# A two-layer transformer block on one core: expert rows weighted where they are made, their sum taken in one VectorE operation, the second attention's VectorE and GpSimd programs rewritten, the setup block dissolved, one-hots laid out contiguously

## The chip, the core and the metric

The kernel runs on one core of a Trainium2 chip. The metric is the device time of one execution, in microseconds (us), of that core. Below, PE is the matrix engine (TensorE), DVE is VectorE, ACT is ScalarE, POOL is GpSimd and SP is SyncE, which issues DMAs.

## The reference

Eight thousand one hundred and ninety-two tokens (128 sequences of 64 tokens, width 128) go through four residual steps. `LN` is a layer norm without scale.

```python
x = x + attention0(LN(x), ctx, ctx)   # 16 heads of width 8, padding mask, biases on q, k, v, o
x = x + moe0(LN(x))                   # RMS norm, 32 experts, top 4 of them, clipped SwiGLU of width 128, biases
x = x + attention1(LN(x), ctx, ctx)   # the same sizes, rotary embedding on q and k, no mask
x = x + moe1(LN(x))                   # 8 experts, top 2, SwiGLU of width 352
```

In `moe0` the result of a token is the sum over its four experts of the expert's output times a softmax weight. All is float32.

## The kernel before

The tokens are 64 tiles of 128; X, the residual stream, stays on the chip. The program is a sequence of blocks. In each block every engine has a program of its own, and the engines wait for each other by semaphores.

- **Setup.** SP loads 35 constants, some of a few bytes, and then the 32 experts' weights (4096 KB for the first of two transfers). DVE casts constants and masks. The block ends before the first attention begins.
- **attention(0) and attention(1)** run over 32 iterations of two tiles each. Every engine's program is a function `body(i, on)` that issues the parts of several iterations at once: in the step of iteration i, PE computes the scores of i, the values of i-1, the projections of i+1 and the inputs of i+2. The first and the last iterations are written out, those between run in a loop of the engine. The order of calls in `body` is the order of the engine's work.
- **Slots.** For every token and chosen expert a one-hot row is written. PE multiplies it with triangular matrices (L1130, L1132), which gives the rank of the token among its expert's tokens; a running sum (L1053, DVE) gives the place of each expert's rows, and DVE turns both into slots. A second block (invert) turns the table round, so that every slot knows its token.
- **Experts0** runs 72 groups of four slot tiles. POOL gathers the tokens' rows (L1316), PE transposes them and multiplies by the two weights, ACT and DVE apply the SwiGLU (L1479 to L1486), DVE copies the result to `YE` (L1492), and SP stores it to `slot_results`.
- **attention(1)** first takes in the result of moe0. POOL gathers for the tokens of an iteration four rows for each of two tiles (`gather`, L408: eight indirect DMAs, in two halves of four). DVE multiplies each row by its weight and adds it to X (`combine`, L531: eight operations of 128x128), takes the statistics for the layer norm (`stats`, L493, L498) and normalises (L514). PE transposes (L853, L855), projects (L860, L861, the second of each two calls gives the rotated halves), and DVE applies cosine and sine (L588) and adds them (L599, `rope`). The heads are then spread into block-diagonal operands, by multiplying with head masks: two heads of four by POOL (L425), two by ACT (L663). PE computes scores (L778), DVE takes row maxima (L540), PE transposes these (L789), computes the scores transposed (L803) and subtracts the maxima (L815), ACT takes exponentials (L655), PE multiplies by the values (L834) and sums the denominators (L840), DVE divides (L580, L582), PE projects the output (L881, L885), and DVE adds it to X (L635). Then the rows are normalised for moe1 (POOL L441 to L446, ACT L698), stored, and the gate's logits are computed (PE L942, DVE L555), from which DVE takes the largest (L568, L572).
- **Slots and experts1** repeat this for 8 wide experts, 36 groups.

Within an iteration of attention(1) PE's order before is: values of i-1, projections, turned scores, rotated projection, values' projection, output of i-1, gate of i-2, inputs of i+2, scores of i+1.

Of the kernel before, what the change touches and what calls it, by code (L numbers as in the profile page):

```python
# [16 lines left out]
F32 = mybir.dt.float32  # L17
# [9 lines left out]
P = 128  # L27
# [14 lines left out]
GROUP = 4  # L42
FLAG = 65536
# [11 lines left out]
ARENA = 15904  # L55

# [38 lines left out]
def build(nc, a, out, ts, ys, bias_parts):  # L95

    with ExitStack() as ctx:
# [14 lines left out]
        wts = sb("wts", [P, TILES, K0])  # L112
# [3 lines left out]
        ident = sb("ident", [P, P])  # L116
        head_of = sb("head_of", [P, 4])
# [6 lines left out]
        cos = sb("cos", [P, S])  # L124
        sin = sb("sin", [P, S])
        ones_f = sb("ones_f", [P, 1])
        power = sb("power", [P, 4])
        max_to = sb("max_to", [P, 4 * S])
        den_of = sb("den_of", [P, 2 * 32])
# [4 lines left out]
        bias_t = sb("bias_t", [P, 9])  # L134
        bias_r = sb("bias_r", [P, 2, D])
        gate_w = sb("gate_w", [P, E0 + E1])
        gate_b = sb("gate_b", [P, E0])
# [29 lines left out]
        const_in = sem("const_in")  # L167
        b_in, b_moved = sem("b_in"), sem("b_moved")
        setup_dve = sem("setup_dve")
        setup_pool = sem("setup_pool")  # L170
        N_CONST = 35
        wide_t = carve(P)
        mask_u8 = arena[:, 256:256 + TILES * S // 4].bitcast(U8)
        seq_f = arena[:, 4096:4096 + P]
        sel_f = arena[:, 4352:4352 + 512]
        bo_f, bo_r = arena[:, 7168:7168 + 2 * D], arena[:, 7680:7680 + 2 * D]
        bo_p = [arena[:, at:at + D].bitcast(BF16) for at in (8192, 8448, 8704)]
# [3 lines left out]
        part_f, rest = (arena[0:E0, at:at + 3 * F0] for at in (5120, 5632))  # L181
        parts = [arena[0:E0, at:at + 3 * F0 // 2].bitcast(BF16) for at in (6144, 6400, 6656)]
        with nc.Block() as block:
            @block.scalar
            def _(act):
                act.dma_start(part_f[:, 0:2 * F0], a["b1_0"]).then_inc(b_in, 16)
                act.dma_start(part_f[:, 2 * F0:3 * F0], a["L0_ffn_b2"]).then_inc(b_in, 16)
                for n, moved in enumerate((1, 3, 4)):

                    act.wait_ge(b_moved, moved)  # L190
                    act.dma_start(bias_parts[n], parts[n]).then_inc(b_in, 16)
                act.wait_ge(b_in, 80)

            @block.sync
            def _(sp):
                row = lambda x: x.rearrange("(a n) -> a n", a=1).broadcast_to([P, D])
                col = lambda x: x.rearrange("(n a) -> n a", a=1)
                loads = [(ident[:], a["ident"]), (head_of[:], a["head_of"]), (wide_t, a["before"]),
                         (cos[:], a["cos"]), (sin[:], a["sin"]), (gate_w[:, 0:E0], a["gate0"]),
                         (gate_w[:, E0:E0 + E1], a["gate1"]),  # L200
                         (Wm[:].rearrange("p w d -> p (w d)").rearrange("p (w d) -> p w d", w=10), a["proj"]),
                         (gate_b[:], a["L0_ffn_gate_b"].rearrange("(a n) -> a n", a=1).broadcast_to([P, E0])),
                         (max_to[:], a["max_to"]), (den_of[:], a["den_of"]),
                         (sel_f, a["sel_of"])]
                for n, name in enumerate(("L0_xattn_bq", "L0_xattn_bk", "L1_xattn_bq", "L1_xattn_bk", "bqr", "bkr",
                                          "L0_xattn_bv", "L1_xattn_bv", "L0_ffn_norm_scale")):
                    loads.append((bias_t[:, n:n + 1], col(a[name])))
                for n, name in enumerate(("L0_xattn_bo", "L1_xattn_bo")):
                    loads.append((bias_r[:, n, :], row(a[name])))
                for r in range(UNITS):  # L210
                    rows = slice(32 * r, 32 * r + 2)
                    loads.append((mask_u8[rows].rearrange("b (i s) -> b i s", i=TILES),
                                  a["mask"].rearrange("(i b) s -> b i s", b=2)))
                    loads.append((mask_u8[32 * r + 4:32 * r + 8].rearrange("b (i w s) -> b i w s", w=2, s=S)[:, :, 0, :],
                                  a["mask"].rearrange("(i q) s -> q i s", q=4)))
                    loads.append((seq_f[rows], a["seq_of"]))
                assert len(loads) == N_CONST
                sp.wait_ge(mask_zero, 2)
                for dst, src in loads:
                    sp.dma_start(dst, src).then_inc(const_in, 16)  # L220

                sp.dma_start(W0a, a["w1_0"]).then_inc(expert_in, 16)
                sp.dma_start(W0b, a["w2_0"]).then_inc(expert_in, 16)

            @block.vector
            def _(dve):
                nc.vector.memset(arena[:, 256:256 + TILES * S // 4], 0.0).then_inc(mask_zero, 1)
                nc.vector.memset(seq_f, 0.0).then_inc(mask_zero, 1)
                nc.vector.memset(ones_b[:], 1.0)
                nc.vector.memset(ones_f[:], 1.0)  # L230
# [1517 lines left out]
```

## Time and profile before

| what | value |
|---|---|
| median of 3 runs | 2355.17 us (2353.69 to 2362.57) |
| profiled execution, its own time | 2349.72 us |
| its span, first to last instruction | 2348.2 us |
| mean granted PE clock | 0.844 of full speed |
| busy share of the span | PE 72%, DVE 51%, POOL 50%, ACT 34% |
| attention(0), iterations | 27 to 400 us |
| slots and invert | 400 to 520 us |
| experts0 | 520 to 1050 us |
| attention(1) | 1050 to 1748 us |
| slots and invert | 1748 to 1812 us |
| experts1 | 1812 to 2348 us |

The shares are means over stages with different limits. What an edit is worth has to be read in the stage that it touches, from what an engine waits for there and how long. In the rows further below a time in brackets is the engine's idle time just before the instruction, with what ended it; "issue" is idle time for which the profile shows nothing that was waited for.

### The profile page before, as it was taken

What the parts mean: (1) busy time and instruction counts of PE and PEld (TensorE: products, weight loads), DVE (VectorE), ACT (ScalarE), POOL (GpSimd) and SP (SyncE); (2) the same over time, 40 slices, a digit from 0 to 9 for tenths busy, and PEclk for the clock granted to TensorE, in tenths of its full rate; (3) what the DMA queues carried; (4) which work ended last, traced back from release to release, by engine and by line L of the source; (5) the groups of instructions that cost most, each with busy time, mean ns of one, the idle gap of its engine ahead of it and who ended that gap; (6) DMA issues with size and microseconds to landing.
All of it is one profiled execution on the core that took longest, in us unless ns stands there. A gap on an engine that the chain in (4) does not pass through costs nothing. (4 is left out here: it accounts for less than half of the span.)

```text
span 2348.2 us, 57991 instructions
## 1 busy us (share of the span) xinstructions
PE 1679.8 (72%) x21068; PEld 1212.9 (52%) x21071; DVE 1186.5 (51%) x3087; ACT 800.5 (34%) x1786; POOL 1180.2 (50%) x1598
## 2 busy tenths in 40 slices
PE   2999997575776787773777777777764199996770
PEld 1666664234665565652455445445542177775550
DVE  3777775862443343444666666666667022222332
ACT  1666663541222222221222322233334044442320
POOL 2666664015555555527556555655521733435536
PEclk9999998787888899885887788788875599997885
DMA  4111110002222222251311111111100212222222
GB/s 154 39 38 36 40 36 14 2 13 55 77 73 74 71 76 75 70 70 48 109 40 39 37 31 40 38 38 36 34 13 11 53 46 54 59 51 64 71 63 72
DMA packets 140657, 120.87 MB, mean 51 GB/s; under 512 B 21475, under 2 KB 126731, under 8 KB 140043
## 3 DMA queue, kind: packets, MB, share of 16 engines
q0 software_dynamic: 26112, 53.53, 9.9%
q1 hardware_dynamic: 114206, 65.84, 9.1%
q8 instruction: 69, 1.13, 0.2%
q14 instruction: 30, 0.25, 0.0%
q10 hardware_dynamic: 240, 0.12, 0.0%
HBM read 78.45 MB, written 40.97 MB: 51 GB/s over the span
## 5 line engine op out<-in xcount | busy, mean ns | idle before, releaser
L1316 POOL DMA_INDIRECT arena<-expert_rows,token_of_slot x432 | 413.7, 958 | 535.4 <-issue 269.0
L425 POOL TENSOR_TENSOR arena<-arena,head_of 128x1024 f32<-128x1024 f32 (+1 forms) x128 | 187.5, 1485 | 219.6 <-DVE arena L599 171.8
L408 POOL DMA_INDIRECT arena<-slot_results,arena x256 | 250.5, 978 | 92.8 <-issue 65.3
L1665 DVE TENSOR_TENSOR arena<-bank,arena 128x352 f32<-128x352 f32 x144 | 75.6, 525 | 356.2 <-ACT arena L1644 262.9
L1598 PE MATMUL bank<-W,arena 128*128 x576 | 209.7, 490 | 13.7 <-issue 12.7
L655 ACT ACTIVATE arena<-bank 128x512 f32<-128x512 f32 x256 | 132.2, 602 | 199.9 <-PE bank L815 181.5
L1612 PE MATMUL bank<-W,arena 128*128 (+1 forms) x864 | 134.2, 295 | 91.2 <-ACT arena L1651 69.3
L1612 PEld LDWEIGHTS bank<-W,arena 128*128 128x128 f32 (+1 forms) x864 | 122.6, 205 | 140.6 <-issue 135.2
L1272 POOL DMA_INDIRECT arena<-slot_results,slot x128 | 121.4, 948 | 124.5 <-DVE arena L1289 51.0
L1411 PE MATMUL bank<-W,arena 128*128 x576 | 180.9, 410 | 0.0
L1479 DVE TENSOR_SCALAR arena<-bank 128x256 f32<-128x256 f32 x144 | 60.9, 423 | 236.3 <-remote 128.7
L540 DVE TENSOR_REDUCE mx<-bank 128x8 f32<-128x512 f32 x256 | 158.5, 681 | 26.1 <-PE bank L778 16.1
L1444 PE MATMUL bank<-arena,ones_b 128*128 x288 | 69.9, 243 | 119.3 <-issue 65.1
L803 PE MATMUL bank<-arena 32*64 32x128 f32 x4096 | 118.3, 281 | 36.7 <-issue 36.4
L1446 PE MATMUL bank<-W,arena 128*128 x576 | 133.9, 358 | 0.0
L1598 PEld LDWEIGHTS bank<-W,arena 128*128 128x128 f32 x576 | 105.5, 204 | 49.9 <-issue 22.2
L834 PE MATMUL bank<-arena,Vp 128*32 128x64 f32 x4096 | 103.4, 253 | 22.7 <-issue 22.5
L803 PEld LDWEIGHTS bank<-arena 32*64 32x64 f32 x4096 | 83.2, 132 | 66.3 <-issue 64.0
L1644 ACT ACTIVATE arena<-bank 128x352 f32<-128x352 f32 x144 | 66.9, 464 | 139.6 <-PE bank L1598 85.8
L834 PEld LDWEIGHTS bank<-arena,Vp 128*32 128x32 f32 x4096 | 85.0, 129 | 57.0 <-issue 56.8
L1242 PE MATMUL bank<-arena 128*128 128x288 f16 (+1 forms) x384 | 86.1, 394 | 39.2 <-ACT arena L1227 21.4
L531 DVE SCALAR_TENSOR_TENSOR X<-arena,wts,X 128x128 f32 (+1 forms) x256 | 100.0, 431 | 27.3 <-DMA arena<-slot_results,arena 26.2
(191 smaller groups left out, 3648.8 us busy)
## 6 DMA issues: line engine op xcount, KB each, us to landing
slot_results<-arena SPq DMA_DIRECT2D x108, 256.0 KB
arena<-in_ctx SPq DMA_DIRECT2D x64, 128.0 KB
expert_rows<-arena SPq DMA_DIRECT2D x64, 128.0 KB
arena<-expert_rows,token_of_slot POOLq DMA_INDIRECT x432
W<-in_w SPq DMA_DIRECT2D x1, 4096.0 KB
X<-in_x SPq DMA_DIRECT2D x32, 128.0 KB, 2.2
arena<-slot_results,arena POOLq DMA_INDIRECT x256
out_x<-arena SPq DMA_DIRECT2D x32, 128.0 KB
```

The source lines that it names most:

```text
L408: nc.gpsimd.indirect_dma_start(out=gb[q][:, k * D:(k + 1) * D], out_offset=None, in_=ys, in_offset=bass.IndirectOffsetOnAxis(ap=gi[q][:, k ...
L425: nc.gpsimd.tensor_tensor(dst[i.par].rearrange("p (b j k) -> p b j k", b=4, j=4)[:, :, 0:n, :], src[i.par].rearrange("p (b k) -> p b k", b ...
L540: nc.vector.tensor_reduce(mx[:].rearrange("p (w c) -> p w c", w=2)[:, :, 32 * r:32 * r + 4], U_[r][:, :].rearrange("p (w j k) -> p w j k", ...
L655: nc.scalar.activation(Pt[r], U_[r][:, :], ACT.Exp, scale=SCALE).then_inc(s["probs"], 1)
L803: nc.tensor.matmul(U_[r][64 * u:64 * u + 64, 128 * sq:128 * sq + 128] .rearrange("p (j q) -> p j q", j=2), Kt[i.par][rows, 64 * sq:64 * sq ...
L834: nc.tensor.matmul(O_[32 * r:32 * r + 32, 64 * sq:64 * sq + 64], Vp[i.par][:, at:at + 32], Pt[r][:, 128 * sq + 64 * j:128 * sq + 64 * j + 64],
L1272: nc.gpsimd.indirect_dma_start(out=gb[q][:, at:at + D], out_offset=None, in_=ys, in_offset=bass.IndirectOffsetOnAxis(ap=slot[:, 2 * n + j, ...
L1316: nc.gpsimd.indirect_dma_start(out=XE[n % R][:, c * D:(c + 1) * D], out_offset=None, in_=ts, in_offset=bass.IndirectOffsetOnAxis(ap=token_ ...
L1411: last = nc.tensor.matmul(h, XT[i.par][:, c * P:(c + 1) * P], W0a[:, bass.ds(x_e, 1), :], start=False, stop=True, skip_group_check=True)
L1446: last = nc.tensor.matmul(y, AT[pv.par][:, c * P:(c + 1) * P], W0b[:, bass.ds(x_e, 1), :], start=False, stop=True, skip_group_check=True)
L1598: last = nc.tensor.matmul(H_[2 * r + u][:, 0:F1], XT[i.par][:, c * P:(c + 1) * P], W1a[:, bass.ds(x_e, 1), u * F1:(u + 1) * F1], start=Tru ...
L1612: last = nc.tensor.matmul(Y_[j.par][:, d * P:(d + 1) * P], AT[d % 2][0:f, k * P:(k + 1) * P], W1b[0:f, bass.ds(x_e, 1), k * P:(k + 1) * P] ...
```

## The change

Five edits.

1. The setup block is gone. Its work stands inside attention(0)'s programs: SP loads the first inputs, then two packed arrays of constants and eight masks, then the expert weights in quarters between further inputs; ACT's queue loads the projection weights and biases; DVE casts after its first steps; each engine waits for a constant where it first uses it.
2. In the slot stages the one-hots are laid out with the choice k outside the tokens, so that PE reads 512 contiguous elements instead of every fourth (layer 0) or every second (layer 1).
3. The weights and expert numbers of a token (8 words) are stored beside its row, which becomes 136 words; experts0 gathers these rows. Three small DVE operations per group (`row_weights`) pick out the weight, and the copy of the result becomes a multiplication by it.
4. In attention(1) the four weighted rows are added by one reduction over the gathered tile (1024 elements to 256, with a stride of 128 elements along the summed axis) and one addition to X, in place of eight operations. The copy of the transposed maxima and the normalising move from DVE to ACT; the spreads of all heads go to ACT, four for the keys and then four for the queries; two small operations of each normalisation go from POOL to DVE.
5. DVE's program of attention(1) is reordered, with the gate's part one iteration later (PE's too: gate of i-3, and the output's projection after it), and POOL's program is written out for all 32 iterations, with the gathers in pairs between its small operations, for iteration i+5 instead of i+4.

```diff
 def gather(i, k):                                   # POOL
-    nc.gpsimd.tensor_copy(gi[q]..., tiles(slot, i)).then_inc(s["index_copied"], 1)
-    for k in range(half * K0, (half + 1) * K0):
+    for j in range(2):
         nc.gpsimd.indirect_dma_start(...)
+def body_with_gathers(i, on):                       # POOL, attention(1)
+    gather(i.at(5), 0)
+    scale_outputs(i.at(-2))
+    gather(i.at(5), 1)
+    scale_inputs(i.at(3))
+    gather(i.at(5), 2)
+    keep_top(i.at(-4))
+    gather(i.at(5), 3)
+def combine(i):                                     # DVE
+    hold(dve, gathered[q], (i.half + 1) * 16 * 2 * K0)
+    nc.vector.tensor_reduce(rows_sum..., gb[q].rearrange("p (i k d) -> p i d k", i=2, k=K0), AX.X, ALU.add)
+    nc.vector.tensor_tensor(tiles(X, i), tiles(X, i), rows_sum..., ALU.add).then_inc(s["combined"], 1)
-def combine(i, k):
-    for j in range(2):
-        nc.vector.scalar_tensor_tensor(xt, gb[q][:, at:at + D], wts[...], xt, ALU.mult, ALU.add)
+def body_with_sums(i, on):                          # DVE, attention(1)
+    for r in range(UNITS):
+        score_unit(i, r)
+    divide(pv)
+    weigh(nx, QKe, P_, bq, bk, cos, "qk")
+    rotate(nx)
+    read_logits(p3)
+    stats(i.at(3), small["st_a"], small["mv_a"], "stats_a", "moments_a")
+    combine(i.at(4))
+    add_output(pv)
+    choose(p3)
+    output_stats(pv)
 def projections(i):                                 # ACT, attention(1)
-    for j in range(pool_heads, 4):
-        for dst, src in ((Kbd, Kt), (Qbd, Qt)):
+    for dst, src, done in ((Kbd, Kt, "kbd"), (Qbd, Qt, "qbd")):
+        for j in range(4):
...
 # slots, PE
-    part = oh[:, c * 512 * K:(c + 1) * 512 * K].rearrange("p (n k) -> p n k", k=K)
+    part = oh[:, c * 512 * K:(c + 1) * 512 * K].rearrange("p (k n) -> p k n", k=K)
     for k in range(K):
-        nc.tensor.matmul(bank[c][:, :], ..., part[:, :, k], ...)
+        nc.tensor.matmul(bank[c][:, :], ..., part[:, k, :], ...)
...
+def row_weights(i):                                 # DVE, experts0, once a group, for the group after
+    dve.wait_ge(slots_in[i.quad], (i.fourth + 1) * 16 * GROUP)
+    nc.vector.tensor_tensor(ck(own), rows[:, :, D + K0:ROW], tile_e[...]..., ALU.is_equal)
+    nc.vector.tensor_tensor(ck(own_w), ck(own), rows[:, :, D:D + K0], ALU.mult)
+    nc.vector.tensor_reduce(row_w[i.quad], ck(own_w), AX.X, ALU.add).then_inc(e["weighed"], 1)
-nc.vector.tensor_copy(YE[pv.par], Y_[:, :]).then_inc(e["y"], 1)
+nc.vector.tensor_tensor(YE[pv.par]..., Y_[:, :]..., row_w[pv.quad]..., ALU.mult).then_inc(e["y"], 1)
```

DVE in attention(1) before the change, from the sum of rotated and plain halves to the end of one written-out iteration; "arena" is scratch memory, "bank" a PSUM bank and X the residual stream:

```order
L599 TENSOR_TENSOR arena<-arena 128x512
L531 SCALAR_TENSOR_TENSOR X<-arena,wts,X 128x128 x2
L514 TENSOR_SCALAR arena<-X,arena 128x128 x2
L531 SCALAR_TENSOR_TENSOR X<-arena,wts,X 128x128 x2
L635 TENSOR_TENSOR X<-bank,X 128x256
L555 COPY arena<-bank 128x16
L531 SCALAR_TENSOR_TENSOR X<-arena,wts,X 128x128 x2
L493 BN_STATS arena<-X 128x6 x2
L498 BN_AGGR arena<-arena 128x2 x2
L568 MAX arena<-arena 128x8 x2
L572 MAX_INDEX arena<-arena 128x8 x2
L531 SCALAR_TENSOR_TENSOR X<-arena,wts,X 128x128 x2
```

The same place after the change, where L627 is the former L599 and L632 the former L635:

```order
L627 TENSOR_TENSOR arena<-arena 128x512
L583 COPY arena<-bank 128x16
L526 BN_STATS arena<-X 128x6 x2
L531 BN_AGGR arena<-arena 128x2 x2
L537 TENSOR_SCALAR arena<-arena 128x2
L539 TENSOR_SCALAR arena<-arena 128x2
L547 TENSOR_REDUCE arena<-arena 128x256
L551 TENSOR_TENSOR X<-X,arena 128x256
L632 TENSOR_TENSOR X<-bank,X 128x256
L596 MAX arena<-arena 128x8 x2
L600 MAX_INDEX arena<-arena 128x8 x2
L526 BN_STATS arena<-X 128x6 x2
```

The four pairs of L531 became L547 and L551, the normalising (L514) is gone, and the addition of the output stands behind the next inputs' statistics.

POOL in attention(1) before the change, one iteration; "power" is a table of exponents, "head_of" the head masks:

```order
L441 TENSOR_SCALAR arena<-arena 128x2
L442 TENSOR_SCALAR arena<-arena 128x2
L444 TENSOR_TENSOR arena<-arena,power 128x2
L446 TENSOR_TENSOR arena<-arena 128x2
L417 TENSOR_SCALAR arena<-arena 128x2
L420 TENSOR_TENSOR arena<-arena,power 128x2
L404 COPY arena<-slot 128x8
L408 DMA arena<-slot_results,arena 128x128 x4
L425 TENSOR_TENSOR arena<-arena,head_of 128x4x128 x2
L408 DMA arena<-slot_results,arena 128x128 x4
```

The same engine after the change, one iteration; the last row holds the last pair of gathers of one step and the first pair of the next:

```order
L456 TENSOR_TENSOR arena<-arena,power 128x2
L460 TENSOR_TENSOR arena<-arena 128x2
L414 DMA arena<-slot_results,slot 128x128 x2
L427 TENSOR_TENSOR arena<-arena,power 128x2
L432 TENSOR_TENSOR arena<-arena 128x2
L414 DMA arena<-slot_results,slot 128x128 x2
L471 COPY top<-arena 128x16
L472 COPY top_at<-arena 128x16
L414 DMA arena<-slot_results,slot 128x128 x4
```

The eight gathers remain, the spreads (L425) and the copy of the indices (L404) are gone, and no gather waits behind a spread any more.

## Rows read from the trace of the kernel before

**Rows 1.** Windows: start:end, length, busy us of PE, PEld, DVE, ACT, POOL; clock; DMA.

```profile
49.00:373.00 324.00, 304.73 (x8010) 221.33 (x8012) 233.68 (x741) 207.34 (x486) 217.44 (x383) 1.00 0.12 36
...
520.00:1050.00 530.00, 391.81 (x2304) 313.04 (x2304) 203.12 (x432) 130.60 (x217) 272.37 (x284) 0.86 0.29 71
...
1080.50:1726.90 646.40, 468.63 (x7613) 319.31 (x7613) 423.69 (x1134) 193.00 (x429) 375.76 (x558) 0.81 0.15 43
```

**Rows 2.** Line 599 (DVE, second attention): count, duration ns, first and last start.

```profile
L599 DVE TENSOR_TENSOR arena<-arena x32: 691/692/693, 1080.5 to 1726.9; 128x512 f32<-128x512 f32 x32
```

**Rows 3.** PE timeline, second attention, one iteration: start, duration, line, operands, idle before.

```profile
1408.64 0.58 PE L942 MATMUL bank<-gate_w,arena 128*128 128x8 f32 x4 [3.50 <-DVE X L635]
...
1411.15 0.83 PE L834 MATMUL bank<-arena,Vp 128*32 128x64 f32 x9
...
1413.13 1.72 PE L834 MATMUL bank<-arena,Vp 128*32 128x64 f32 x53 [1.15 <-issue]
...
1418.27 0.96 PE L803 MATMUL bank<-arena 32*64 32x128 f32 x43
...
1421.79 0.41 PE L803 MATMUL bank<-arena 32*64 32x128 f32 x6 [0.99 <-issue]
...
1423.64 0.59 PE L861 MATMUL bank<-arena,Wm 128*128 128x256 f32 x2
```

**Rows 4.** PE timeline, first attention, one iteration.

```profile
203.71 1.05 PE L778 MATMUL bank<-arena 32*64 32x256 f32 x32
...
205.27 1.10 PE L834 MATMUL bank<-arena,Vp 128*32 128x64 f32 x64
...
209.13 1.14 PE L803 MATMUL bank<-arena 32*64 32x128 f32 x63
```

**Rows 5.** POOL timeline, second attention, the same iteration.

```profile
1405.18 2.12 POOL L425 TENSOR_TENSOR arena<-arena,head_of 128x512 f32<-128x512 f32 x2 [5.02 <-DVE arena L599]
...
1407.45 1.05 POOL L408 DMA_INDIRECT arena<-slot_results,arena  x1 [0.15 <-issue]
...
1413.06 0.72 POOL L444 TENSOR_TENSOR arena<-arena,power 128x2 f32<-128x2 f32 x1
...
1416.10 1.09 POOL L408 DMA_INDIRECT arena<-slot_results,arena  x1 [0.79 <-POOL arena L404]
...
1419.99 0.95 POOL L408 DMA_INDIRECT arena<-slot_results,arena  x1 [0.30 <-issue]
```

**Rows 6.** DVE timeline, second attention, end of the same iteration.

```profile
1424.27 0.88 DVE L588 SCALAR_TENSOR_TENSOR arena<-bank,bias_t,sin 128x256 f32<-128x256 f32 x2 [2.56 <-PE bank L861]
...
1425.18 0.69 DVE L599 TENSOR_TENSOR arena<-arena 128x512 f32<-128x512 f32 x1
```

**Rows 7.** ACT timeline, second attention, end of the same iteration.

```profile
1425.91 1.70 ACT L663 ACTIVATE arena<-arena,head_of 128x256 f32<-128x256 f32 x4 [0.68 <-DVE arena L599]
```

**Rows 8.** DVE by line, second attention: count, busy us, mean ns, idle before.

```profile
L531 DVE SCALAR_TENSOR_TENSOR X<-arena,wts,X 128x128 f32 (+1 forms) x256 | 100.0, 431 | 27.3 <-DMA arena<-slot_results,arena 26.2
...
L580 DVE RECIPROCAL arena<-bank 128x256 f32<-128x256 f32 x32 | 55.9, 1748 | 0.4 <-PE bank L840 0.4
```

**Rows 9.** DVE timeline in the second slot stage: a sum over contiguous elements.

```profile
1772.65 1.22 DVE L1085 TENSOR_REDUCE arena<-arena 128x64 f32<-128x1024 f32 x1
```

**Rows 10.** Line 1486 (DVE, first experts): all groups, then the last six.

```profile
L1486 DVE SCALAR_TENSOR_TENSOR arena<-arena x72: 691/693/728, 537.4 to 1041.7; 128x512 f32<-128x512 f32 x72
...
L1486 DVE SCALAR_TENSOR_TENSOR arena<-arena x6: 692/693/693, 1018.6 to 1041.7; 128x512 f32<-128x512 f32 x6
```

**Rows 11.** DVE timeline, start of the kernel.

```profile
35.27 0.49 DVE L493 BATCH_NORM_STATS2 arena<-X 128x6 f32<-128x128 f32 x2 [8.77 <-DMA X<-in_x]
...
48.86 2.48 DVE L540 TENSOR_REDUCE mx<-bank 128x8 f32<-128x512 f32 x4 [4.54 <-PE bank L778]
```

**Rows 12.** PE timeline, first slot stage, two matmuls that follow each other.

```profile
408.25 0.63 PE L1130 MATMUL bank<-arena,rank_of 128*128 128x512 bf16 x1
...
408.70 0.63 PE L1132 MATMUL bank<-arena,ones_b 128*128 128x512 bf16 x1
```

More of the change, by code:

```diff
@@ L55 @@
 ARENA = 15904
+ROW = D + 2 * K0
 class Step:
@@ L353, in bodies @@
                     at(n)
+                    if n == -1 and rest:
+                        rest(eng)
                 with eng.Fori(2, (ITERS - 4) // 2) as m:
@@ L380, in _ @@
                         load(Step(0, n, base))
+                        if not layer and n == 0:
+                            constants["load_constants"](sp)
+                        if not layer and n >= 2:
+                            constants["load_experts"](sp, n - 2)
+                    if not layer:
+                        constants["store_bias_parts"](sp)
                     if layer:
@@ L488, in _ @@
+                    if layer:
+                        for n in range(-5, ITERS + 4):
+                            body_with_gathers(Step(0, n, base), lambda k: 0 <= n + k < ITERS)
+                    else:
+                        constants["clear_values"](pool)
+                        bodies(pool, body)
                 @block.vector
@@ L747, in body @@
                             normalise(ex)
+                    if not layer:
+                        constants["load_weights"](act)
                     bodies(act, body)
@@ new lines, in output @@
+                    def output(i):
+                        pe.wait_ge(s["o_normed"], i.g + 1)
+                        if not layer and isinstance(i.n, int) and i.n == 0:
+                            pe.wait_ge(bo_split, 11)
+                        nc.tensor.matmul(R_[:, 0:2 * D].rearrange("p (w d) -> p w d", w=2), ones_b[:],
+                                         bo3[layer][:].unsqueeze(1).broadcast_to([P, 2, D]), start=True, stop=False,
+                                         skip_group_check=True)
+                        for w in range(2):
+                            last = nc.tensor.matmul(R_[:, w * P:(w + 1) * P],
+                                                    aoT[i.par][:, w * P:(w + 1) * P], wo, start=False, stop=True,
+                                                    skip_group_check=True)
+                        last.then_inc(s["wo_psum"], 1)
@@ new lines, in rows_turned, with gate @@
+                    def rows_turned(i):
+                        pe.wait_ge(s["t_ready"], i.g + 1)
+                        for w in range(2):
+                            last = nc.tensor.transpose(M_[:, w * P:(w + 1) * P],
+                                                       t[i.par][:, w * P:(w + 1) * P], ident[:])
+                        last.then_inc(s["tt_psum"], 1)
+                    def gate(i):
+                        pe.wait_ge(s["tt"], i.g + 1)
+                        for w in range(2):
+                            last = nc.tensor.matmul(R_[:, w * n_e:(w + 1) * n_e],
+                                                    tT[i.par][:, w * P:(w + 1) * P], gw, start=True, stop=True)
+                        last.then_inc(s["gate_psum"], 1)
```

632 lines of the change are left out of this document (341 added, 291 removed).

## The prediction

> **What bounds the kernel now.** I read the busy times by stage first. No engine is full over the kernel, but the stages differ. In the first attention PE is busy 304.73 us of 324 at the full clock, in the second 468.63 of 646.4 at 0.81, and the experts lie between [rows 1]. So the second attention is the loosest stage. Its period is read from one line that stands once in an iteration: L599 starts 32 times from 1080.5 to 1726.9 us [rows 2], which is 646.4/31 = 20.85 us.
>
> Next the timelines of one such iteration, engine by engine, for what ends last. PE idles 3.50 us for L635's addition before the gate's matmul at 1408.64 [rows 3]; the addition stands on DVE behind a part of the gathered sum. Then PE is slow at two places without waiting for any engine. L834's 64 matmuls run from 1411.15 to 1414.85, 3.70 us, where the first attention needs 1.10; L803's 64 run from 1418.27 to 1422.20, 3.93, where it needs 1.14 [rows 3, 4]. The profile calls these gaps "issue". Both stretches lie a little behind a cluster of four gathers on POOL, 1407.45 and 1416.10 to 1420.94 [rows 5]. I take it that PE gets its work more slowly while gathers are under way: 2.6 + 2.8 = 5.4 us per eight gathers. The first experts agree: their groups take (1041.7−537.4)/71 = 7.10 us with four gathers each, and (1041.7−1018.6)/5 = 4.62 when no gathers are left [rows 10], 2.5 us per four gathers.
>
> The rest of the loop follows from the same rows. PE ends the rotated projection at 1424.23 [rows 3], DVE goes from 1424.27 to 1425.87 [rows 6], the spreads end 2.12 us after that on POOL [rows 5], and then PE still has gate and inputs before the next scores, held up by those 3.50 us.
>
> **Second attention, the main term.** I rebuild the loop for the new order. *PE, scores to turned scores:* in the first attention from 203.71 to 209.13, less the 0.51 between scores and L834 that is the inputs' part, now elsewhere: 5.42 − 0.51 = 4.9 [rows 4]. *L803:* 1.14 [rows 4]. *Subtracting the maxima and the rotated projection:* from 1422.20 to 1424.23, 2.03 [rows 3]. *Sine and sum on DVE:* 1.60 [rows 6]. *Spread of the keys on ACT:* four operations of the kind of L663, 1.70 [rows 7]; scores wait for the keys alone, the queries' four are done before L803 asks for them. Sum 11.4, with hand-overs 11.5 us. The gate no longer stands in it: in the new PE order its waits have an iteration more, and gate, values' projection, output and inputs fit beside sine, sum and spread.
>
> To this comes the hold-up by gathers, which are not removed. POOL issues eight per iteration some 1.25 us apart, between (1420.94−1416.10)/4 = 1.21 and (1419.99−1416.10)/3 = 1.30 [rows 5], together 10 us. Two normalisations and two copies stand between them; with 0.72 for each power [rows 5] and as much again for products, copies and waits, an estimate, they add 2.5 and make a train of 12.5 us. It begins when the next inputs' statistics are done, some 3 us behind the rotated projection, so it covers the next scores, values and turned scores: nearly all of the 5.4 us fall on the loop. T = 11.5 + 5.4 = **16.9 us**.
>
> Bounds of T: PE's own work is 304.73/31 = 9.8 in the first attention [rows 1] and about the same here, with the hold-up 15.3; POOL gives 12.5. DVE is busy 423.69/31 = 13.7 now; 100.0/31 = 3.2 for L531 leave [rows 1, 8], one reduction, one addition and four small ones come. The reduction over strided rows is not in the trace. From below: a contiguous one of the same 1024 elements took 1.22 us [rows 9]. From above: the dearest DVE row per element is the reciprocal, 1748 ns for 256 [rows 8], 7.0 us for 1024. Then DVE would need up to 13.7 − 3.2 + 7.0 + 1.2 = 18.7 and be the bound. I take 1.22, as that row is the same operation on the same count.
>
> The Trainium skill speaks against this value: "SBUF — State Buffer", section "Door 1: The DMA port swizzle", says that each access to a new 16-byte line pays a penalty, and with a stride of 512 bytes every element is in a new line. By it the reduction would stand nearer the upper bound, and the sum nearer T = 18.7, 47 us more than mine.
>
> The last five iterations have no gathers; 13 us each, between 11.5 and DVE's 13.7. The stage: 26 × 16.9 + 5 × 13 = 504, against 646.4: −142. At its ends I add 12 us: the first inputs are scaled two pairs of gathers later (5), and the pipeline is a step deeper at the end (7). Both are estimates from the period. Together −130.
>
> **Setup.** DVE's statistics wait for X until 35.27, and the first score maxima start at 48.86, 13.6 us later [rows 11]. Now X's load stands ahead of the constants, and the casts come between. Best case: nothing of the block's 27 us stays (−27). Worst: constants and casts are still waited for, half stays (−13). I take −22, the first maxima at about 27 us, because the load that held X up most, 35 transfers of constants, is now two arrays.
>
> **Slots.** Two matmuls of 512 columns that follow each other start 408.70 − 408.25 = 0.45 us apart [rows 12], at the full clock; layer 0 has 32 of them, 14.5 us, and DVE's scan waits for their counts. What contiguous rows bring is not in the trace: nothing at the least; at the most, by the cheapest columns that it shows, 32 of 256 in 1.05 us for L778 [rows 4], 2.1 us for 32 of 512 and so −12. Those matmuls use a quarter of the array each, so I stay nearer to nothing: −5, and +1 for the new casts on DVE, −4.
>
> By the Trainium skill ("TensorE: Matmul & The Clock Gate", section "Back-to-back issue gap") an isolated matmul of 512 columns needs 216 ns warm; the row shows about twice that. By the rule the 32 would take 7 us, and this term would be −7 in place of −4.
>
> **Experts0.** Per group three DVE operations come, on at most 16 elements a row, and the copy of L1492 becomes a product of the same size. Each costs more than nothing and less than the 0.69 of L1486 with 512 elements [rows 10]; I take 0.28 with its wait, 0.85 for three, 61 us over 72 groups if nothing hid them (149 at 0.69). DVE is busy 203.12 of 530 us here [rows 1], 4.5 idle in each group, so they lie beside other work; PE, held by the gathers, is the bound. They stand at the head of DVE's step and wait for the next group's gather, which PE waits for as well. +5, from 0 to +61.
>
> **Sum** against the profiled execution: 2349.7 − 130 − 22 − 4 + 5 = 2199. The median of the runs stands 5.5 us above that execution, so 2204 us. With T open the time is 26T + 1765.
>
> **Rivals.**
> *A, the gathers in pairs hold PE less.* For it: the small operations between them, and PE's program has work that could run ahead. Against: the experts lose as much with evenly issued gathers. T between 13 and 15.3, DVE or POOL as the bound: at 13, 2103 us.
> *B, a dear reduction.* At its upper bound DVE sets T = 18.7, 2251 us. For it: a stride that no row shows. Against: nothing in the rows makes an operation dear that adds. The skill's sentence on 16-byte lines, cited above, stands on its side.
> *C, more hold-up than before.* The train now covers 12.5 of 17 us; if PE loses 0.9 of the gather time instead of 0.54, T = 11.5 + 9 = 20.5, 2298 us. For it: in the gap of 0.99 us ahead of 1421.79 PE stands still [rows 3]. Against: 2.6 and 2.8 us per four gathers, and 2.5 in the experts.
> *The change does little:* a handshake of POOL's written-out program with DVE keeps the old period of 20.85: 2307 us.
> *The other side, slower:* PE stands still for the whole train, pauses included, and nothing of it lies beside other work: T = 11.5 + 12.5 = 24, 2389 us. The change is worth nothing from T = 22.7 on.
>
> **How the numbers follow.** Forecast, T from 15.3 to 18.2: 0.52, 2163 to 2238 us. A: 0.17. B: 0.07. C, T from 18.2 to 22: 0.14. Little: 0.04, its time inside C's. Other side: 0.06. Forecast 2204. The range leaves out the far ends of A and C: 2115 (T = 13.5) to 2290 (T = 20.2). What a measurement of this kernel can tell from no change is about 0.5%, 12 us. Faster by more: 0.52 + 0.17 + 0.07 + 0.14 + 0.01 = 0.91; within: 0.03; slower: 0.06.
>
> **What would show it.** The successor of L599 should recur every 16.9 us, and about 13 in the last five. PE's 64 matmuls of the values and of the turned scores should still show "issue" gaps, together some 5.4 us; if they are gone, A. The strided reduction should take about 1.2 us. POOL should idle once in an iteration, on DVE's statistics. The first score maxima should start near 27 us, the 32 matmuls of the slots stand under 0.45 us apart, and the experts' period stay at 7.1 us. I am wrong if the reduction costs several us, if the hold-up scales with how the gathers are spread, or if the experts' DVE falls behind.

## The result, and the profile after

The changed kernel is slower: 2390.99 us median of 10 runs (2385.13 to 2402.92) against 2352.54 us of the kernel before, ratio 1.0168 (95% interval 1.0145 to 1.0191). One run of the kernel before took 3927 us and is left out of the ratio. 2204 us was forecast. The profiled execution has a span of 2387.3 us against 2348.2, 39.1 us more. Read at lines that both kernels have, this is where they came from:

| stretch | before, us | after, us | change |
|---|---|---|---|
| start to the first score maxima | 48.9 | 27.2 | −21.6 |
| first maxima to DVE's first operation on the slots | 348.8 | 353.2 | +4.4 |
| slots, to the running sum | 17.8 | 13.4 | −4.4 |
| running sum to the first group of experts0 | 121.9 | 123.0 | +1.1 |
| experts0, 71 periods | 504.3 | 544.0 | +39.7 |
| to the first sum of rotated halves | 38.8 | 45.5 | +6.7 |
| second attention, 31 periods | 646.4 | 659.1 | +12.7 |
| the rest | 621.3 | 621.8 | +0.5 |

The two middle stages are read from one line each, as in [rows 2, 10]; L627 is the former L599 and L1623 the former L1486.

```profile
L627 DVE TENSOR_TENSOR arena<-arena x32: 691/692/693, 1106.4 to 1765.5; 128x512 f32<-128x512 f32 x32
```

```profile
L1623 DVE SCALAR_TENSOR_TENSOR arena<-arena x72: 691/692/744, 516.9 to 1060.9; 128x512 f32<-128x512 f32 x72
```

The second attention's period is (1765.5−1106.4)/31 = 21.26 us in the mean of all 31, and 21.8 in the steady part; 16.9 was forecast for the steady part and 504/31 = 16.3 for the mean. PE's timeline of one iteration (start, duration, line, operands, idle before), from the scores (L835, the former L778) to the rotated projection, answers to [rows 3]:

```profile
1451.68 1.12 PE L835 MATMUL bank<-arena 32*64 32x256 f32 x32 [0.58 <-ACT arena L706]
1452.73 0.77 PE L891 MATMUL bank<-arena,Vp 128*32 128x64 f32 x28
...
1456.92 0.34 PE L891 MATMUL bank<-arena,Vp 128*32 128x64 f32 x2 [0.52 <-issue]
1458.38 0.33 PE L891 MATMUL bank<-arena,Vp 128*32 128x64 f32 x2 [1.12 <-issue]
...
1461.28 0.80 PE L891 MATMUL bank<-arena,Vp 128*32 128x64 f32 x20 [1.00 <-issue]
...
1461.87 2.01 PE L897 MATMUL bank<-arena,fixed 128*32 128x256 f32 x15
1463.81 1.22 PE L917 MATMUL bank<-arena,Wm 128*128 128x256 f32 x2
...
1466.67 1.43 PE L860 MATMUL bank<-arena 32*64 32x128 f32 x64
...
1469.50 0.59 PE L918 MATMUL bank<-arena,Wm 128*128 128x256 f32 x2
```

And POOL at the same time:

```profile
1451.05 0.72 POOL L427 TENSOR_TENSOR arena<-arena,power 128x2 f32<-128x2 f32 x1 [8.60 <-DVE arena L539]
...
1452.58 1.03 POOL L414 DMA_INDIRECT arena<-slot_results,slot  x1 [0.48 <-issue]
...
1459.14 0.94 POOL L414 DMA_INDIRECT arena<-slot_results,slot  x1 [0.30 <-issue]
1460.09 0.75 POOL L456 TENSOR_TENSOR arena<-arena,power 128x2 f32<-128x2 f32 x1
...
1461.66 1.02 POOL L414 DMA_INDIRECT arena<-slot_results,slot  x1 [0.48 <-issue]
```

The values' 64 matmuls (L891, the former L834) now take from 1452.73 to 1462.2, 9.4 us instead of 1.10. Six gathers are issued from 1452.58 to 1460.08. Twenty-eight matmuls get through at the start, then PE issues one to four, mostly one or two, about every 0.75 us (twice after 1.45), and the last twenty-odd leave at once 1.2 us after the end of the sixth gather. The turned scores (L860, the former L803) meet no gather and take 1.43: the hold-up of two places has moved to one and grown, from 5.4 to 8.3 us. Behind it PE's granted clock is at its lower level (columns as in [rows 1], the clock is the third from the end):

```profile
1452.80:1461.80 9.00, 3.53 (x63) 2.28 (x67) 4.70 (x19) 2.33 (x6) 6.98 (x11) 0.73 0.23 62
1461.90:1465.90 4.00, 4.00 (x31) 2.61 (x24) 1.20 (x1) 0.00 (x0) 1.73 (x2) 0.50 0.12 33
```

In those 4.0 us denominators and projections run at 1.2 GHz after nine us in which PE was busy for 3.53. They were 2.05 at the full clock in the sum (1.05 for L840's kind, 1.0 for the projections).

### The profile page after: what moved, and what is told of

It is laid out like the page before. It is cut to its first block and busy times, and to the rows that moved or that the text cites. A ratio compares the mean times of both kernels' runs of the same rounds, so it can differ in the third digit from the quotient of the medians.

```text
span 2387.3 us, 58026 instructions
## 1 busy us (share of the span) xinstructions
PE 1672.9 (70%) x21068; PEld 1210.0 (51%) x21071; DVE 1162.8 (49%) x3147; ACT 882.4 (37%) x2010; POOL 1088.5 (46%) x1438
## 5 line engine op out<-in xcount | busy, mean ns | idle before, releaser
L414 POOL DMA_INDIRECT arena<-slot_results,slot x256 | 246.6, 963 | 118.7 <-issue 87.7
L891 PE MATMUL bank<-arena,Vp 128*32 128x64 f32 x4096 | 152.8, 241 | 145.1 <-issue 145.1
L891 PEld LDWEIGHTS bank<-arena,Vp 128*32 128x32 f32 x4096 | 100.8, 120 | 201.6 <-issue 201.2
L608 DVE RECIPROCAL arena<-bank 128x256 f32<-128x256 f32 x64 | 112.1, 1752 | 151.6 <-PE bank L897 151.6
L1389 POOL DMA_INDIRECT arena<-slot_results,slot x128 | 121.1, 946 | 121.3 <-DVE arena L1406 52.5
L1616 DVE TENSOR_SCALAR arena<-bank 128x256 f32<-128x256 f32 x144 | 61.0, 424 | 233.7 <-remote 146.3
L427 POOL TENSOR_TENSOR arena<-arena,power 128x2 f32<-128x2 f32 x64 | 46.0, 718 | 269.4 <-DVE arena L539 266.7
L437 POOL TENSOR_TENSOR arena<-arena,fixed 128x1024 f32<-128x1024 f32 x64 | 121.4, 1917 | 44.3 <-ACT arena L716 44.3
L783 ACT ACTIVATE arena<-bank 128x256 f32<-128x256 f32 x64 | 24.5, 383 | 298.5 <-PE bank L948 298.5
L1739 PEld LDWEIGHTS bank<-W,arena 128*128 128x128 f32 x576 | 105.1, 203 | 45.5 <-issue 17.7
L1564 PEld LDWEIGHTS bank<-arena,ones_b 128*128 128x128 bf16 x288 | 31.6, 110 | 181.5 <-issue 181.4
L1791 ACT ACTIVATE arena<-bank 128x256 f32<-128x256 f32 x144 | 55.1, 383 | 166.0 <-remote 80.3
```

The costliest lines, as they stand in the source:

```text
L414: nc.gpsimd.indirect_dma_start(out=gb[i.par][:, to:to + D], out_offset=None, in_=ys, in_offset=bass.IndirectOffsetOnAxis(ap=slot[:, at, k: ...
L437: nc.gpsimd.tensor_tensor(dst[i.par].rearrange("p (b j k) -> p b j k", b=4, j=4), src[i.par].rearrange("p (b k) -> p b k", b=4).unsqueeze( ...
L608: nc.vector.reciprocal(rec, O_[:, 2 * D:4 * D]).then_inc(s["o_recip"], 1)
L891: nc.tensor.matmul(O_[32 * r:32 * r + 32, 64 * sq:64 * sq + 64], Vp[i.par][:, at:at + 32], Pt[r][:, 128 * sq + 64 * j:128 * sq + 64 * j + 64],
L1389: nc.gpsimd.indirect_dma_start(out=gb[q][:, at:at + D], out_offset=None, in_=ys, in_offset=bass.IndirectOffsetOnAxis(ap=slot[:, 2 * n + j, ...
L1739: last = nc.tensor.matmul(H_[2 * r + u][:, 0:F1], XT[i.par][:, c * P:(c + 1) * P], W1a[:, bass.ds(x_e, 1), u * F1:(u + 1) * F1], start=Tru ...
```

## Experiments

Theory H: PE gets its work late while POOL issues gathers; what is held is a string of many small matmuls. Rivals: D, the bytes in flight hold it; L, the loop is bound by hand-shakes, ACT's eight spreads or the strided reduction. Ratios are to the kernel before on the chip of the same runs; on these four chips it took 2314 to 2342 us. On one of them the changed kernel itself has a period of 20.76 us. The first four runs, the two clusters that are really apart and the four gathers are single executions, read by their periods. Edits are shortened; conditions on the iteration are left out.

**One row of four.** `for j in range(2)` in `gather` only for k = 0, and `combine` waits for two gathers.

> Leaves out three of the four gathered rows of a token in the second attention (two indirect DMAs per iteration instead of eight; the sum still runs over the whole buffer). Theory H: PE's issue, and its signals, are held while POOL issues gathers without a break; an unbroken train of eight costs 8 us, a short one of two at most 1. Then the successor of L599 recurs every 12.5 to 14 us instead of about 21.7, and the 64 matmuls of the values take 1.1 to 2 us instead of 9. Rival D: the bytes in flight hold PE; a quarter of the bytes leaves a quarter of 8 us, a period near 15.5. Rival L: the loop is bound by its hand-shakes, the eight spreads on ACT or the strided reduction; the period stays above 19 us.

```profile
L627 DVE TENSOR_TENSOR arena<-arena x32: 691/692/693, 1073.0 to 1491.6; 128x512 f32<-128x512 f32 x32
```

The period is 13.50 us, the values' 64 matmuls take 1.10, the execution 2108.26 us. L falls: spreads, reduction and the new order run at 13.5 us.

**Short rows.** A quarter of the bytes in as many gathers.

```diff
-out=gb[i.par][:, to:to + D], out_offset=None, in_=ys,
+out=gb[i.par][:, to:to + 32], out_offset=None, in_=ys.rearrange("r (q d) -> (r q) d", q=4)
```

> The second attention's eight gathers per iteration each fetch 32 instead of 128 words per token (other words than the reference's, a quarter of the bytes; as many instructions and as many rows). Theory H (the issuing of gathers holds PE): nothing changes, period 21 to 22 us, the values' 64 matmuls still take 8 to 9.5 us. Rival D (the bytes hold PE): the hold-up falls to about 2 us, period near 15.5. Rival L: period unchanged, so it does not separate H from L; the run before this does.

```profile
L627 DVE TENSOR_TENSOR arena<-arena x32: 691/691/693, 1095.9 to 1743.3; 128x512 f32<-128x512 f32 x32
```

20.88 us, no less than the 20.76 of the changed kernel. D falls.

**Two clusters**, the second behind a wait for the values' matmuls.

```diff
+scale_outputs(i.at(-2)); scale_inputs(i.at(3))
+gather(i.at(5), 0); gather(i.at(5), 1)
+keep_top(i.at(-4))
+pool.wait_ge(s["o_psum"], i.g)
+gather(i.at(5), 2); gather(i.at(5), 3)
```

> The reference's result. POOL's program of the second attention issues the same eight gathers as two clusters of four, with the small operations ahead of the first and the second cluster waiting for the values' matmuls of the step. Theory H: two holds of 2.7 us, as in the kernel before, in place of one of 8: period 17 to 18.5 us, the whole kernel 2270 to 2310 us. Rival D: the same bytes, the same hold-up, period 21 to 22. Rival L: 21 to 22, 2390 us.

2407.38 us, period (1802.5−1095.8)/31 = 22.8. The wait was for matmuls of an earlier step, long ended: the eight gathers made one train, and the values took still longer (1459.61 to 1471.41 in one iteration). H's 17 to 18.5 was not tested by this; a later run does it.

**Behind the turned scores.** `pool.wait_ge(s["t_psum"], (i.g + 1) * UNITS)` ahead of four gathers, then the small operations, `pool.wait_ge(s["o_psum"], i.g + 1)`, and the other four gathers.

> The reference's result. POOL issues four gathers once PE has ended the turned scores, then the small operations, and four more once the values' matmuls have ended, so that neither cluster begins ahead of a long run of small matmuls. Theory H: at most 2 to 3 us of hold-up are left on the loop, period 14 to 16 us, the kernel 2190 to 2250 us. Rival D: the bytes still meet PE at the proj and maxima stretches, period 18 to 22. Rival L: 21 to 22, 2390 us.

2229.81 us, period (1621.4−1097.0)/31 = 16.9, in the steady part 17.05: the same eight gathers, 4 us less, though above the 14 to 16 that H gave. The values' string takes 1.10 again; the turned scores are held by the second four (20.6 us of "issue" in 18 iterations).

**The same without the second wait.**

> The reference's result. As the run that waits for the turned scores, but without the second wait: four gathers once PE has ended the turned scores, then the small operations, then the other four at once. Theory H (PE is held while gathers are issued, after a stock of work is used up): the second four begin about when the scores do and end before the maxima are turned, so they meet only part of the values' matmuls; period 14 to 16 us against 17.05 with the second wait, the kernel 0.93 to 0.95 of the kernel before. A rival by which only the number of gathers counts: period 17 as there, 0.96.

Ratio 0.959 (0.9544 to 0.9636), 2217 us. The first and the last start of the line give (1608.2−1091.9)/31 = 16.65 us, steady part 16.97: the rival's figure, not H's. The number of gathers alone does not explain it either, since as many gave 20.76 in the changed kernel. Which string meets the gathers changes from one iteration to the next. Here it is neither the values' nor the denominators':

```profile
1457.56 1.27 PE L891 MATMUL bank<-arena,Vp 128*32 128x64 f32 x62
...
1458.69 1.05 PE L897 MATMUL bank<-arena,fixed 128*32 128x256 f32 x14
```

The turned scores pay more often than those: 16.4 us ahead of them in the 300 us from 1200, 4.2 ahead of the denominators, 2.5 ahead of the values.

**Two clusters, really apart.** The edit of "Two clusters", with `pool.wait_ge(s["o_psum"], i.g + 1)`.

> The reference's result. The changed kernel with its eight gathers per iteration as two clusters of four that are really apart: the first where it stood, the second once the values' matmuls of the next step have ended (the earlier run with this aim waited for matmuls that had long ended, so its eight gathers made one train). Theory H: two shorter holds, about 3 us each in place of one of 8 to 12, period 17 to 19 us. A rival by which each gather costs PE the same wherever it stands: 21 to 22, as in the changed kernel.

PE, first the turned scores with the second cluster of a step, then the values with the first of the next, and POOL:

```profile
1442.70 1.12 PE L860 MATMUL bank<-arena 32*64 32x128 f32 x44
...
1446.97 0.37 PE L860 MATMUL bank<-arena 32*64 32x128 f32 x4 [0.97 <-issue]
...
1454.19 0.52 PE L891 MATMUL bank<-arena,Vp 128*32 128x64 f32 x18
...
1459.54 1.24 PE L891 MATMUL bank<-arena,Vp 128*32 128x64 f32 x35 [1.14 <-issue]
```

```profile
1441.37 0.98 POOL L414 DMA_INDIRECT arena<-slot_results,slot  x1 [3.48 <-PE bank L897]
...
1445.15 0.95 POOL L414 DMA_INDIRECT arena<-slot_results,slot  x1 [0.31 <-issue]
...
1453.84 1.03 POOL L414 DMA_INDIRECT arena<-slot_results,slot  x1 [0.54 <-issue]
...
1457.67 0.95 POOL L414 DMA_INDIRECT arena<-slot_results,slot  x1 [0.31 <-issue]
```

Period 20.84, as the changed kernel. H with its price per cluster falls; the rival's figure comes out, but its rule, the same price wherever a gather stands, does not agree with the 16.7 to 16.9 of the two runs before. What both strings do is the same: each goes on in full 0.9 us after the last gather of its cluster has ended (1446.10 to 1446.97, 1458.62 to 1459.54). The values' string begins 0.35 us into its cluster and loses 5.6 us (6.7 instead of 1.1), the turned scores' begins 1.3 us into its own and loses 3.5.

**Four gathers**, those of k = 0 and k = 2.

> The changed kernel with four instead of eight gathers per iteration in the second attention (every second row of a token left out of the sum, its place in the buffer summed all the same). Theory P, each gather issued beside PE's short matmuls adds about its own 1.25 us to the period, wherever it stands in a train: from 13.63 us with two and 21.5 with eight, 1.31 each, so 16.0 to 16.6 with four. Theory H as first put, a stock covers a short train and only what is longer is paid: 14 us or less.

```profile
1441.29 0.70 PE L891 MATMUL bank<-arena,Vp 128*32 128x64 f32 x25
...
1446.92 1.01 PE L891 MATMUL bank<-arena,Vp 128*32 128x64 f32 x28 [0.49 <-issue]
```

```profile
1441.11 1.03 POOL L414 DMA_INDIRECT arena<-slot_results,slot  x1 [0.48 <-issue]
...
1445.17 0.94 POOL L414 DMA_INDIRECT arena<-slot_results,slot  x1 [0.30 <-issue]
```

Period 17.76 us, in the steady part 18.73, above both expectations. The four gathers stand together at the values' string, which takes 6.8 us. So neither the length of the train nor a price per gather, the same wherever it stands, gives the periods; the place does: a string of 64 small matmuls that meets gathers is held until about 0.8 to 1.2 us after the last of them, whatever number had been issued before it began. The two gathers of the first run stood beside projections and cost nothing that shows; PE waits for DVE there. The same reading fits the kernel before: L803 goes on at 1421.79, 0.85 us after the fourth gather's end at 1420.94 [rows 3, 5].

**No weights in the experts.** `row_weights` and the hold on `weighed` are gone, YE is a copy, DVE in pairs as before.

> The changed kernel without the rows' weights in the first experts: no small DVE operations, the result is copied unweighted, POOL's gathers wait for PE's transposes alone, as before; the rows stay 136 words long. Leaves the softmax weights out of the first experts' result. Theory W (the weights' operations, or the later release of the row buffers, cost the 40 us that the first experts lost): the groups fall from 7.6 to about 7.1 us, the kernel to 1.000 of the kernel before. Rival R (the rows of 544 instead of 512 bytes cost it): groups stay at 7.5 to 7.7, ratio 1.015.

**Long rows in the kernel before.** Its table of rows is 136 words wide, nothing else.

> The kernel before with rows of 136 words in the table that the experts gather from (8 words of no use behind each row), nothing else; the reference's result. Rival R: the first experts' groups go from 7.1 to 7.6 us, ratio 1.015 to 1.02. Theory W: ratio 0.998 to 1.004.

**Weights behind the clipping.**

> The reference's result. The changed kernel with the three small operations of the rows' weights behind the clipping of the current group instead of at the head of DVE's step. Theory W by its second form (the row buffers come free later, so gathers bunch): they come free 1 to 3 us later still, groups of 7.7 to 8 us, ratio 1.02 to 1.03. By its first form (DVE's time at the head delays the clipping): groups get back to 7.2 to 7.4, ratio 1.002 to 1.01. Rival R: no change, 1.015 to 1.02.

**Weights last**, behind the weighting of the result.

> The reference's result. The changed kernel with the rows' weights at the end of DVE's step in the first experts, behind the weighting of the result. Theory W1 (the three operations cost what they keep DVE from clipping and multiplying, wherever they stand on its chain; the groups are bound by the chain through PE, DVE and ACT, not by PE alone): groups of 7.0 to 7.3 us, ratio 1.000 to 1.010, as or a little better than with the weights behind the clipping (7.23). Theory W2 (later release of the row buffers): 7.5 to 8, ratio 1.015 to 1.03.

**Weights twice**, the second time into memory that nobody reads.

> The reference's result. The changed kernel with the rows' weights of the first experts computed twice, the second time into memory that nobody reads. Theory W1, DVE's small operations stand on the chain that sets the groups: 0.5 to 0.7 us more per group, groups of 8.0 to 8.3 us against 7.5, ratio 1.028 to 1.040. Rival, PE bound by gathers with DVE beside it and the loss due to something else in the edit: groups of 7.5 to 7.7, ratio 1.013 to 1.019.

**The changed kernel again.**

> The changed kernel itself, on the chip of these runs, for comparison: ratio 1.0145 to 1.0191 if the ratio does not depend on the chip; groups of the first experts 7.5 us, as in the runs above that left them unchanged, period 21.3 to 21.8 us.

Its period, 20.76 us, lies below what was expected; its groups do not.

The line that is L1623 in the changed kernel, in five runs: the changed kernel, "the same without the second wait" (its experts are those of the changed kernel), without weights, with weights behind the clipping, and twice:

```profile
L1623 DVE SCALAR_TENSOR_TENSOR arena<-arena x72: 691/693/695, 513.5 to 1050.3; 128x512 f32<-128x512 f32 x72
```

```profile
L1623 DVE SCALAR_TENSOR_TENSOR arena<-arena x72: 691/693/694, 516.0 to 1046.8; 128x512 f32<-128x512 f32 x72
```

```profile
L1620 DVE SCALAR_TENSOR_TENSOR arena<-arena x72: 691/692/756, 513.0 to 1007.7; 128x512 f32<-128x512 f32 x72
```

```profile
L1624 DVE SCALAR_TENSOR_TENSOR arena<-arena x72: 691/693/745, 514.4 to 1027.8; 128x512 f32<-128x512 f32 x72
```

```profile
L1633 DVE SCALAR_TENSOR_TENSOR arena<-arena x72: 691/692/762, 519.4 to 1076.1; 128x512 f32<-128x512 f32 x72
```

| kernel | chip | us per group | ratio (95% interval) |
|---|---|---|---|
| changed | B | 7.56 | 1.0132 (1.0074 to 1.0190) |
| no weights | A | 6.97 | 0.9943 (0.9910 to 0.9977) |
| weights behind the clipping | A | 7.23 | 1.0081 (1.0049 to 1.0113) |
| weights last | B | 7.42 | 1.0144 (1.0091 to 1.0197) |
| weights twice | C | 7.84 | 1.0241 (1.0203 to 1.0280) |
| before, long rows | A | 6.74 | 1.0011 (0.9981 to 1.0040) |

The letters tell which runs share a chip. Long rows cost nothing; R falls. Groups are best compared on one chip: the changed experts take 7.48 us on A ("the same without the second wait"), 7.56 on B and 7.56 on C (the run with four gathers). On A the weights cost 7.48 − 6.97 = 0.51 us a group, close to the time that three operations keep DVE (0.17 us each, started 0.2 apart). Placed behind the clipping they cost 0.26.

"Weights last" does not move them in DVE's steady order. In the changed kernel and in this run they stand between the weighting of one group's result (L1630, here L1628) and the clipping of the next (L1616, here L1614):

```profile
713.23 0.69 DVE L1630 TENSOR_TENSOR arena<-bank,arena 128x512 f32<-128x512 f32 x1 [5.24 <-remote]
713.84 0.17 DVE L1598 TENSOR_TENSOR arena<-arena,tile_e 128x16 f32<-128x16 f32 x1
...
714.35 0.42 DVE L1616 TENSOR_SCALAR arena<-bank 128x256 f32<-128x256 f32 x1
```

```profile
709.82 0.69 DVE L1628 TENSOR_TENSOR arena<-bank,arena 128x512 f32<-128x512 f32 x1 [4.15 <-remote]
710.43 0.17 DVE L1598 TENSOR_TENSOR arena<-arena,tile_e 128x16 f32<-128x16 f32 x1
...
710.96 0.43 DVE L1614 TENSOR_SCALAR arena<-bank 128x256 f32<-128x256 f32 x1
```

What it changes is that a group's weights are formed a step later, so that its row buffer comes free a step later. That takes 0.14 us a group less on B, where W2 wanted more, and misses the 7.0 to 7.3 of W1, which counted on a place away from the clipping. A later release alone shows no cost; the place ahead of the clipping does, as 0.25 of the 0.51 are won back behind it. A second set adds 0.28 instead of the 0.5 to 0.7 of W1, so DVE's time ahead of the clipping is paid in part. What the other 0.26 is was not separated. Nor is it settled why groups without weights still take 0.23 us more than those of the kernel before with long rows, on the same chip.

**Both improvements**, and **weighting in the sum** (no weights in the experts; the gathered rows are multiplied in two operations ahead of the reduction):

> The reference's result. Both improvements together: gathers of the second attention as four, small operations, four, behind the turned scores, and the rows' weights behind the clipping in the first experts. If the two are independent: 0.959 times (1 - 0.0085), 0.950 to 0.953 of the kernel before; period 16.6 to 17.2 us, groups of 7.2 us.

> The reference's result. No weights in the first experts (as in the run without them); the gathered rows are multiplied by their weights in the second attention, two operations of 128x512 on DVE ahead of the one reduction; gathers as four, small operations, four, behind the turned scores. Theory W1 with P: experts back to 6.9 to 7.1 us a group, 15 to 20 us less than with late weights, and 1.4 us of DVE per iteration beside PE's hold-up, period 16.9 to 17.6: ratio 0.942 to 0.956. Rival, DVE now sets the period: 18.5, ratio 0.965 to 0.975.

```diff
+for j in range(2):
+    nc.vector.tensor_tensor(rows[:, j], rows[:, j], pay[...]..., ALU.mult)
```

0.9517 (0.9477 to 0.9556), 2201 us, and 0.9494 (0.9466 to 0.9523), 2222 us on a chip where the kernel before takes 2342. The two cannot be told apart. Groups are 7.19 and 7.03 us, periods 16.67 and 17.15, all as expected. Both beat the kernel before and the changed one.

## Why the prediction was wrong

Of the 187 us between forecast and measurement some 150 lie in the second attention (−130 forecast, 6.7 + 12.7 + 0.5 measured) and 35 in the first experts.

**Hold-up in the second attention: the step that failed.** "To this comes the hold-up by gathers, which are not removed", 5.4 us per eight gathers. That number was read where PE's strings began late in a cluster: L834 3.7 us and L803 2.2 us after their first gather [rows 3, 5]. (Both strings' last matmuls end 0.1 us later than was read, so it would have been 5.6.) I carried it over as a price of the gathers, though the new order starts them when the scores start, so that the values' string meets six from the first. It loses 8.3 us. Rival C had the size, by another mechanism (PE losing a larger share); its T was 20.5, and I gave it 0.14. "The change does little" had 20.85, by a handshake that no run shows. The clock was left out: denominators and projections behind the hold-up take 4.0 us at 1.2 GHz, 2.0 more than in the sum. 16.9 + 2.9 + 2.0 = 21.8 stands against 21.8 in the steady part, 21.26 over all and 22.1 in the iteration shown. The train itself was sized about right: 11.35 us from 1452.58 to 1463.93, where the sum had 12.5 (0.72 for each power and as much again would have made it 12.9).

**The chain without gathers** was right in size: 11.5 us; the last three periods of the changed kernel are 13.4, 11.6 and 11.1. For an iteration that also sums rows it was not: with two gathers that hold no string the period is 13.5, since PE waits for DVE's score maxima:

```profile
1314.02 0.44 PE L846 MATMUL bank<-fixed,mx 128*128 128x128 f32 x2 [2.10 <-DVE mx L568]
```

This row is from the run with one row of four; L846 is the former L789.

**The reduction**: 1.22 us was taken, from [rows 9].

```profile
1450.97 1.97 DVE L547 TENSOR_REDUCE arena<-arena 128x256 f32<-128x1024 f32 x1
```

With a stride it takes 1.88 to 1.97 us, about 0.7 more than the contiguous one of as many elements. The Trainium skill's sentence on 16-byte lines ("SBUF — State Buffer", section "Door 1: The DMA port swizzle") has the right sign; the measured price is far from the upper bound, and DVE did not become the bound of the changed kernel.

**Experts0**: "they lie beside other work; PE, held by the gathers, is the bound", +5. Measured +39.7. DVE's idle time was an average: it lies where DVE waits for PE, while the small operations stand ahead of the clipping that PE waits for. The unhidden price was stated as 61 us; the runs on chip A give 0.51 × 71 = 36 for the weights, and the 0.23 us a group beside them stays open.

```profile
L1616 DVE TENSOR_SCALAR arena<-bank 128x256 f32<-128x256 f32 x128 | 54.2, 423 | 202.2 <-remote 132.6 <-PE bank L1531 58.7 <-issue 10.7
...
L1602 DVE TENSOR_TENSOR arena<-arena 128x16 f32<-128x16 f32 x64 | 11.2, 175 | 2.2
L1605 DVE TENSOR_REDUCE arena<-arena 128x4 f32<-128x16 f32 x64 | 10.9, 170 | 2.2
L1598 DVE TENSOR_TENSOR arena<-arena,tile_e 128x16 f32<-128x16 f32 x64 | 10.7, 168 | 0.0
```

DVE by line in this stage: 202 us of idle time ahead of L1616, and yet three operations of 0.17 us each cost a group 0.51 us, 7%.

**Setup** came out at the first maxima, forecast at about 27 us:

```profile
27.23 2.45 DVE L568 TENSOR_REDUCE mx<-bank 128x8 f32<-128x512 f32 x4
```

Of the 21.6 us 4.4 are lost again in the rest of the first attention; why was not tried.

**Slots**: −4 forecast, −4.4 measured. Two of the 32 matmuls, which before stood 0.45 us apart [rows 12]:

```profile
388.86 0.38 PE L1241 MATMUL bank<-arena,ones_b 128*128 128x512 bf16 x1
389.08 0.38 PE L1239 MATMUL bank<-arena,rank_of 128*128 128x512 bf16 x1
```

0.22 us apart at the full clock; the first ten, at 1.2 GHz, stand 0.43 apart. The strided ones stood 0.45 apart at either level. The Trainium skill's 216 ns ("TensorE: Matmul & The Clock Gate", section "Back-to-back issue gap") is met by contiguous rows, and the strided ones at the full clock needed twice that. The first ten (2.1 us) and DVE's longer casts (0.7) took back what that rule would have given beyond −4. One reading in this term was off: the matmuls of L778 are 32*64, an eighth of 128*128 and not a quarter.

**Ends**: +12 forecast, +6.7 at the start and 0.5 at the end; the first of the 31 periods is another 7.8 longer than before (33.4 us against 25.6). **The other side** came in, but not by its mechanism: PE did not stand still for the whole train, and T = 22.7 was not reached; 12.7 us in the periods and 39.7 in the experts together outweighed setup and slots. That its 2389 us lies 2 us from the measurement is chance.

## What to carry to other kernels

A hold-up read from a trace is not a price of the work that causes it: it depends on when the held work arrives. Before moving such work, lay its new times over the timeline of the engine that it holds; here two gathers beside projections cost nothing that shows, and four beside 64 small matmuls held these for 3.5 to 5.7 us. And an engine's idle share says nothing of three small operations ahead of the one that everybody waits for.

## What the runs showed of the hardware

While POOL issues indirect DMAs, PE issues a string of small matmuls mostly by one or two about every 0.75 us, after some 9 to 44 that still pass at full pace, and recovers 0.8 to 1.2 us after the issue of the last gather has ended. It is not the bytes: with a quarter of them the period is 20.88 us against 20.76. Nor do the transfers start it: in the iteration shown, PE's first gap begins at 1453.50, and up to 1454.2 no packet of that train of gathers has moved. It is not the loading of PE's code: from 1430 to 1477 us, through two held strings, the changed kernel's trace has no packet of an instruction queue. It is not POOL's work as such: in the first attention POOL is busy for 217 of 324 us, and PE 304.73 [rows 1]. PE's signals may be late as well: in the changed kernel DVE, idle from 1434, begins the maxima at 1436.19, although PE's scores ended at 1431.51 by the trace, which models the ends of matmuls. What in the chip is shared was not found.
